# Decoder layer on eight cores: other orders in openings and pairs, a folded mixing matrix, fp32 products and unread products on TensorE

**Profiler page.** One profiled execution on the slowest core, in us unless ns is written; L12 is line 12 of the kernel. 1 busy time (PEld: TensorE's weight loads), 2 busy tenths in 40 slices (PEclk: granted clock), 3 DMA queues, 4 the chain that ended last, 5 costly groups with the idle time before them and its releaser, 6 DMA issues.

```text
span 210.8 us, 3794 instructions; the slowest of 8 cores (205.0 to 210.8 us)
## 1 busy us (share of the span) xinstructions
PE 189.0 (90%) x1436; PEld 143.4 (68%) x1436; DVE 143.0 (68%) x347; ACT 109.0 (52%) x223; POOL 32.5 (15%) x48
## 2 busy tenths in 40 slices
PE   0398999999999999999999989959999999999960
PEld 0276978787998889788998867624555555656740
DVE  0307666878885958477897667865888898362484
ACT  3319947465616361444323334654787777585332
POOL 8100392000000660000000030860000000000000
PEclk9999999999999999999999999975999999999997
DMA  5996097000020399206000042022000000000002
GB/s 89 259 145 253 0 313 312 5 0 2 7 96 0 68 123 131 79 3 249 0 5 0 0 91 61 0 75 67 13 0 5 1 7 2 1 3 0 0 0 99
DMA packets 9058, 13.52 MB, mean 64 GB/s; under 512 B 1232, under 2 KB 6032, under 8 KB 9040
## 3 DMA queue, kind: packets, MB, share of 16 engines
q1 hardware_dynamic: 8480, 12.88, 23.8%
q0 software_dynamic: 128, 0.26, 1.5%
q10 hardware_dynamic: 432, 0.13, 0.3%
HBM read 9.57 MB, written 0.52 MB: 48 GB/s over the span
## 4 chain that ended last, share of the span: by engine, by line
PE 69%; DVE 12%; DMA 7%; ACT 4%; POOL 3%; issue 2%; SPq 0%; DVEq 0%; POOLq 0%; ACTq 0%
PE ps_PJ L230 16%; PE ps_OA L521 8%; PE ps_T L230 7%; PE ps_T L510 5%; PE ps_S L230 4%; PE ps_S L491 4%; PE ps_S L309 3%; DMA arena<-in_w_vg 3%; DMA arena<-in_w_qo 3%; PE ps_PJ L510 2%; PE ps_OA L349 2%; PE ps_OB L349 2%; DMA arena<-arena 2%; PE ps_PJ L491 2%; PE ps_OB L322 2%
## 5 line engine op out<-in xcount | busy, mean ns | idle before, releaser
L1089 DVE TENSOR_REDUCE rowmax<-ps_S 128x1 f32<-128x512 f32 x43 | 28.2, 683 | 7.3 <-PE ps_S L491 7.2
L890 ACT ACTIVATE arena<-ps_T 128x512 f32<-128x512 f32 x33 | 18.5, 595 | 5.1 <-PE ps_T L510 5.1
L491 PE MATMUL ps_S<-keys_area,arena 96*128 96x512 bf16 x43 | 16.7, 399 | 0.8 <-DMA arena<-arena 0.4
L510 PE MATMUL ps_T<-arena,keys_area 98*128 98x256 bf16 x86 | 16.6, 283 | 0.6 <-DMA arena<-mrow 0.4
L764 ACT ACTIVATE arena<-ps_PJ 128x512 f32<-128x512 f32 x16 | 9.7, 606 | 12.8 <-PE ps_PJ L230 12.8
L230 PE MATMUL ps_T<-wvg_hi,ta_hi 128*128 128x512 f32 x18 | 7.7, 429 | 8.8 <-DVE wvg_lo L941 8.8
L1089 DVE TENSOR_REDUCE rowmax<-ps_PJ 128x1 f32<-128x512 f32 x21 | 14.3, 682 | 1.1 <-PE ps_PJ L491 1.1
L230 PE MATMUL ps_PJ<-ta_hi,wqk_hi 128*128 128x512 f32 x32 | 14.1, 439 | 0.9 <-DVE wqk_lo L941 0.9
L946 DVE SCALAR_TENSOR_TENSOR arena<-arena 128x512 f32<-128x512 f32 x16 | 11.1, 692 | 4.1 <-ACT arena L765 3.9
L521 PE MATMUL ps_OA<-arena,v 128*32 128x256 f32 x176 | 13.8, 408 | 0.0
L714 POOL MEMSET keys_area<- 2x8192 bf16 x1 | 6.9, 6919 | 37.3 <-DVE wqk_lo L941 37.3
(11 more groups left out here) (254 smaller groups left out, 513.7 us busy)
## 6 DMA issues: line engine op xcount, KB each, us to landing
keys_area<-arena SPq DMA_DIRECT2D x12, 128.0 KB, 6.0
arena<-arena SPq DMA_DIRECT2D x22, 64.0 KB, 2.5
keys_area<-in_w_vg SPq DMA_DIRECT2D x2, 512.0 KB, 8.2
keys_area<-in_w_qk SPq DMA_DIRECT2D x2, 512.0 KB, 8.7
arena<-in_w_out SPq DMA_DIRECT2D x2, 512.0 KB, 5.1
arena<-in_dft SPq DMA_DIRECT2D x1, 768.0 KB, 5.1
arena<-in_x_turned SPq DMA_DIRECT2D x2, 256.0 KB, 5.3
arena<-in_w_vg SPq DMA_DIRECT2D x2, 256.0 KB, 6.7
```

The lines of the kernel that those rows point to most:

```text
L491: pe.matmul(ps[bank][:], qs[0:STACK, h, t * P:(t + 1) * P], ks[0:STACK, h, :], start=True, stop=True).then_inc(full_dve[bank], 1)
L510: last = pe.matmul(ps[bank][:, e * HALF:(e + 1) * HALF], ks[0:STACK + 2, h, kt * P:(kt + 1) * P], qs[0:STACK + 2, h, u * HALF:(u + 1) * HA ...
L890: act.activation(probs[n % 3][:, 2 * jj:2 * jj + 2, :], ps[bank][:].rearrange("p (h t) -> p h t", h=2), ACT.Exp).then_inc(evacuated[bank], 1)
L1089: dve.tensor_reduce(dst, ps[bank][:], X, ALU.max).then_inc(evacuated[bank], 1)
```

**Old kernel.**

| what | value |
|---|---|
| median of 3 runs | 212.97 us (212.24 to 236.04) |
| profiled execution: time | 212.61 us |
| profiled execution: span of the slowest core (core 0) | 210.8 us |
| spans of cores 0 to 7 | 210.8, 205.0, 208.3, 210.8, 210.0, 209.9, 207.3, 208.0 us |
| mean granted TensorE clock of cores 0 to 7 | 0.978, 0.999, 0.978, 0.978, 0.982, 0.970, 0.981, 0.992 |
| busy on core 0: TensorE, VectorE, ScalarE, GpSimd | 189.0, 143.0, 109.0, 32.5 us |
| chain that ended last | PE 69%, DVE 12%, DMA 7%, ACT 4%, POOL 3%, issue 2% |

**Task.**

```python
# x: 8 x 512 x 256, ctx: 8 x 512 x 256, all fp32
def attn(x):                      # 16 heads of 64, causal linear attention
    q, k, v = split(x @ w_qkv); gate = sigmoid(x @ w_gate)
    q, k = elu(q) + 1, elu(k) + 1
    out = (causal(q k^T) v) / (sum of the same weights + 1e-6) * gate
    return out @ w_out
def xattn(x, ctx):                # 16 heads of 16, softmax over 512 keys
    q, k, v = x @ W_q + b_q, ctx @ W_k + b_k, ctx @ W_v + b_v
    return softmax(q k^T / 4) v @ W_o + b_o
def ffn(x):                       # equals x @ M + bias, M made of w_real, w_imag
    return real(ifft(fft(x) @ (w_real + i w_imag))) + bias
x = layernorm(x + attn(x))
x = layernorm(x + xattn(x, ctx))
x = layernorm(x + ffn(x))
```

**Modification.** TensorE's opening starts with the products that need only high parts. In each pair the keys are turned first, the states are formed before the next projections, and ScalarE splits weights at another place; the last pair's projected sums stay in PSUM, with the residual added there. The mixing matrix comes from weights folded by symmetry on GpSimd, with half the table; its residual is added as an identity. Query projections go tile by tile. GpSimd does the second group of maxima before it adds the bias to x, and this group's place on TensorE is one step later. `unread_keys` makes bf16 products of the keys whose result nothing reads. In the tail the bias is two fp32r rows, half 0 is mixed in pieces, and half 1 is projected and mixed by fp32 products of the whole values, without high and low parts.

```diff
...
-        MAXIMA_STEPS = {4 * grp - 4: grp for grp in range(1, NG)}
+        MAXIMA_STEPS = {1: 1, **{4 * grp - 4: grp for grp in range(2, NG)}}
         TURN_STEPS = {**{4 * grp + 6: grp for grp in range(NG - 2)}, 4 * NG - 3: NG - 2}
         QUERY_BANKS = [(PJ0, PJ1), (PJ0, OA)]
-        MIX_AFTER = 11
+        LATE_QUERIES_AFTER = {5: 0, 8: 1}
...
+            def project_queries(u, m):
+                bank = QUERY_BANKS[u][m]
+                claim(bank)
+                cols = slice(m * P, (m + 1) * P)
+                for c in range(NC):
+                    if m == 0:
+                        turned_bank, use = x1_turned[u, c]
+                        pe.wait_ge(evacuated[turned_bank], use)
+                    last = three(ps[bank][:, 0:HALF], [h[:, c, cols] for h in weight(WQ)],
+                                 [h[:, c, u * HALF:(u + 1) * HALF] for h in tb], c == 0, c == NC - 1)
+                last.then_inc(queries_projected, 1)
...
+            def add_bias(sums, bias, begins=True):
                 for bank, col in sums:
-                    pe.matmul(ps[bank][:, col:col + C], ones_row[:], bias, start=col == 0, stop=False,
-                              skip_group_check=True)
+                    last = pe.matmul(ps[bank][:, col:col + C], ones_parts, bias, start=begins and col == 0,
+                                     stop=not begins, skip_group_check=True)
+                if not begins:
+                    last.then_inc(full_dve[bank], 1)
...
             def contributions(p):
-                claim(OB)
+                bank, base = states_at(p)
+                claim(bank)
...
-            for c in range(NC):
-                pe.wait_ge(w_lo_done, VG0[c] + 1)
-                for t, bank in enumerate(FIRST_VALUES):
-                    last = three(ps[bank][:], [h[:, c, t * P:(t + 1) * P] for h in ta],
-                                 [wvg_hi[:, c, 0, :], wvg_lo[:, c, 0, :]], c == 0, c == NC - 1)
-                    if c == NC - 1:
-                        last.then_inc(full_act[bank], 1)
+            def values_product(c, t, bank, i, j):
+                return pe.matmul(ps[bank][:], ta[i][:, c, t * P:(t + 1) * P], (wvg_hi, wvg_lo)[j][:, c, 0, :],
+                                 start=c == i == j == 0, stop=c == j == 1, skip_group_check=True)
+            pe.wait_ge(w_hi_done, VG00 + 1)
+            for t, bank in enumerate(FIRST_VALUES):
+                values_product(0, t, bank, 0, 0)
+            pe.wait_ge(w_lo_done, XT0 + 1)
+            for t, bank in enumerate(FIRST_VALUES):
+                values_product(0, t, bank, 1, 0)
+            pe.wait_ge(w_lo_done, VG00 + 1)
+            for t, bank in enumerate(FIRST_VALUES):
+                values_product(0, t, bank, 0, 1)
+            pe.wait_ge(w_lo_done, VG01 + 1)
+            for t, bank in enumerate(FIRST_VALUES):
+                values_product(1, t, bank, 0, 0)
+                values_product(1, t, bank, 1, 0)
+                values_product(1, t, bank, 0, 1).then_inc(full_act[bank], 1)
...
             for p in range(PAIRS):
                 last_pair = p == PAIRS - 1
                 for side in range(2):
                     pe.wait_ge(evacuated[PJ[side]], qk_use[p, side])
+                turn_keys(p)
                 pair_scores(p)
                 if not last_pair:
+                    contributions(p)
                     pe.wait_ge(w_lo_done, QK[(p + 1) // 2] + 1)
                     project_qk(p + 1, 0)
                 else:
-                    project_late(0)
-                contributions(p)
+                    evacuated_last(T1)
+                    pe.wait_ge(w_lo_done, OUT1 + 1)
+                    project_late(0, False)
+                    contributions(p)
                 if not last_pair:
                     project_qk(p + 1, 1)
-                else:
-                    project_late(1)
                 for g, t in values_in(p)[:1]:
                     pe.wait_ge(w_lo_done, (VG01, VG1, VG2, VG3)[g] + 1)
                     values_gate(g, t, VALUES_BANKS)
                 if p >= 1:
                     turn_og(p - 1)
-                claim(OA)
-                evacuated_last(S0, S1)
-                attend(p, 0, OA, 0)
-                pe.wait_ge(state_ready, p + 1)
+                if last_pair:
+                    claim(OA)
+                    evacuated_last(S0, S1)
+                    attend(p, 0, OA, 0)
+                    add_residual(X1_SUMS[0], 0, False)
+                    pe.wait_ge(state_ready, p + 1)
+                else:
+                    evacuated_last(S0, S1)
+                    pe.wait_ge(state_ready, p + 1)
+                    attend(p, 0, OA, 0)
                 attend(p, 1, OA, 2 * V1).then_inc(full_dve[OA], 1)
                 for g, t in values_in(p)[1:]:
                     values_gate(g, t, VALUES_BANKS)
-                attend(p, 2, OB, 3 * V1)
-                attend(p, 3, OB, 5 * V1).then_inc(full_dve[OB], 1)
+                if not last_pair:
+                    claim(OB)
+                attend(p, 2, OB, late_tiles_at(p))
+                attend(p, 3, OB, late_tiles_at(p) + 2 * V1).then_inc(full_dve[OB], 1)
...
+            def mix_matrix(d):
                 if d == 0:
-                    pe.wait_ge(evacuated[SPECTRUM_BANKS[s]], spectrum_use[s])
-                    if s == 0:
-                        claim(T1)
+                    claim(MIX)
+                    evacuated_last(SPECTRUM)
                 for f in range(NC):
-                    last = pe.matmul(ps[T1][:, d * C:(d + 1) * C], specT[:, s, f, d * P:(d + 1) * P],
-                                     table[:, tab, f, :], start=(d == s == f == 0), stop=(s == f == 1),
+                    last = pe.matmul(ps[MIX][:, d * C:(d + 1) * C], waves[:, f, d * P:(d + 1) * P],
+                                     spectrum_rows[:, f, :], start=(d == f == 0), stop=(f == NC - 1),
                                      skip_group_check=True)
-                if s == d == 1:
-                    last.then_inc(full_act[T1], 1)
-            begin_x1(0)
+                last = pe.matmul(ps[MIX][:, d * (C + P):d * (C + P) + P], ident, ident_mixed[:], start=False,
+                                 stop=True, skip_group_check=True)
+                if d == NC - 1:
+                    last.then_inc(full_act[MIX], 1)
+            def unread_keys(count, bank=SPECTRUM):
+                for _n in range(count):
+                    pe.matmul(ps[bank][:], ks[0:STACK, 0, 0:P], ks[0:STACK, 0, :], start=True, stop=True)
             evacuated_last(T1)
+            project_into(X1_SUMS[0], 0, PAIRS - 2, ta, 0)
             turn_og_half(0)
+            claim_sums(X1_SUMS[1])
+            add_residual(X1_SUMS[1], 1, True)
             turn_og_half(1)
-            pe.wait_ge(w_lo_done, OUT1 + 1)
-            last_out_project(0)
-            begin_x1(1)
-            last_out_project(1)
-            pe.wait_ge(four_landed, 32)
-            spectrum(0, 0, 0)
+            evacuated_last(OG_BANKS[0])
+            project_into(X1_SUMS[0], 0, PAIRS - 1, ta, 1, stop=True)
+            project_late(1, True)
+            project_into(X1_SUMS[1], 1, PAIRS - 2, ta, 0)
+            evacuated_last(OG_BANKS[1])
+            project_into(X1_SUMS[1], 1, PAIRS - 1, ta, 1, stop=True)
             turn_x1(0)
-            spectrum(0, 0, 1)
+            pe.wait_ge(spec_folded, 1)
+            spectrum(0)
             pe.wait_ge(w_lo_done, QO + 1)
-            for c in range(NC):
-                project_queries(0, c)
-            spectrum(0, 1, 0)
-            spectrum(0, 1, 1)
-            spectrum(1, 0, 0)
-            spectrum(1, 0, 1)
+            project_queries(0, 0)
+            spectrum(1)
+            project_queries(0, 1)
+            mix_matrix(0)
             turn_x1(1)
             pe.sem_inc(residual_free, 1)
-            spectrum(1, 1, 0)
+            mix_matrix(1)
+            pe.wait_ge(keys_stacked[0], ALL_TERMS)
+            unread_keys(3)
+            evacuated_last(T0)
...
+            def add_whole(sums, i, w, c):
+                pe.wait_ge(evacuated[turned[c][0]], turned[c][1])
+                bank, col = sums[i]
+                last = pe.matmul(ps[bank][:, col:col + C], whole_turned[:, c, i * P:(i + 1) * P], w[:, c, :],
+                                 start=False, stop=c == NC - 1, skip_group_check=True)
+                if c == NC - 1:
+                    last.then_inc(full_dve[bank], 1)
...
+            def mix_late():
                 for i in range(2):
                     for c in range(NC):
-                        add_turned(OUT_SUMS[u], i, (mix_hi, mix_lo), u, c)
-            pe.wait_ge(rows_landed, 32)
+                        add_whole(OUT_SUMS[1], i, w_spec[:, 3], c)
             pe.wait_ge(filled, 8)
             for i in range(AHEAD):
                 scores_by_query(i)
                 if i == FIRST_MAXIMA_AFTER:
                     max_rows(0)
-                if i == 0:
-                    spectrum(1, 1, 1)
```

(165 more changed lines are left out.)

177 lines of the change are left out of this document (96 added, 81 removed).

**Effect.** The kernel now needs 4.1% less time.

| what | before | after |
|---|---|---|
| median | 212.61 us (209.25 to 236.04, 4 runs) | 202.16 us (201.81 to 202.33, 4 runs) |
| profiled execution: time, span of the slowest core | 212.61, 210.8 us | 202.03, 200.2 us (core 6) |
| clock, lowest to highest core | 0.970 to 0.999 | 0.990 to 0.999 |

The ratio is 0.9591, 95% interval 0.9472 to 0.9709: the kernel is about 4% faster. Executions over 1.5% above a kernel's fastest count as slow and are left out of ratios, here 212.97 and 236.04 us. Ratios of the experiments are to those, so they are not to be compared with 0.9591; their times are to be compared with 202.16 us, since the body of stage 2, which no experiment on the changed kernel touches, took 42.7 us in all of them.

The account below looks back on a forecast made before the run. The prediction took TensorE to bound stages 1 and 2, with gains only at four places where it waits. Terms of -1.5, -1.5, -2, -2 and -1.5 us summed to -8.5 us, giving 204.5 us, range 200 to 209.5.

Parts of the forecast that it names:

- four places where TensorE waited: Opening, handover, start of stage 2 and tail: the waits where the prediction placed all gains, -8.5 us in sum.
- the opening of stage 2: Start of stage 2: early second maxima, about -2 us; full clock afterwards, about -2 us on the slow cores.
- the stand: Start of stage 2: TensorE stands while GpSimd does bias and low part before the second maxima; maxima first, about -2 us.
- The step that expects the full clock: Start of stage 2: without the stand and with unread products between scores, full clock, about -2 us on slow cores.
- Opening of stage 1: Start on high parts alone, 0.70 us earlier, and earlier split of query and key weights against 0.92 us idle: about -1.5 us.
- Handover: First query tile no longer waits for second's products or other half's statistics; two VectorE additions go: about -1.5 us.
- Tail: fp32 bias products (1.06 us), residual products and one low-part subtraction leave the path: about -1.5 us.
- fp32 products of whole values: Tail: claimed to take about as long as the three products they replace.
- Pairs: Stage 1: TensorE has hardly a gap, so no gain was forecast; the new order was named as a risk.
- the risk that states before projections would wait for VectorE: Pairs: 1 us waits in each of 7 lower the clock; 216 us with other gains halved; slower had chance 0.04.
- the 5.8 us between cores 0 and 1: Start of stage 2: core 1, at a clock of 0.999, took 5.8 us less than core 0; cited for the clock gain.

**Why the kernel became faster, and where the prediction was right and wrong.**

The kernel went from 212.61 to 202.16 us (ratio 0.9591, 0.9472 to 0.9709). The prediction said 204.5 us, with a range of 200 to 209.5 us, from four places where TensorE waited, 8.5 us in all. The time lies in the range and the largest gain is where it was expected. In the mean of the cores the four places gave 8.1 us of the 8.5 us, and 1.4 us came from the pairs, which the prediction put at nothing. That the sum comes so near is in part luck, as the terms below were off by up to 1.1 us either way.

**Main cause: the opening of stage 2, 3.7 of 9.5 us (mean of the cores).** Before, GpSimd added a bias to x (2.35 us) and split the mixing matrix (1.26 us) before the second group of row maxima. TensorE stood 1.4 us for them on every core, and on six of eight its clock fell to the 1.2 GHz level for 3.4 or 6.8 us. The prediction had 2 us for the stand and 2 us for the clock. The traces give another split. The stand was 1.4 us long, and with the maxima put first in the kernel before, 0.5 us of it stayed: the stretch took 21.0 us, against 21.9 us on the two cores whose clock had been kept, so the order itself gives 0.9 us. The fall cost 3.0 us on a core that it struck fully (24.9 against 21.9 us), 1.9 us in the mean of the cores. The last 0.9 us, from 21.0 to 20.1 us, came with the rest of the change; fewer products between the score tiles is the likely reason, not shown alone. So the step that failed is the sizing of this term: the stand was put at twice its worth, the clock too low for the slow cores, and a third part was missing.

The step that expects the full clock, once the stand is gone and unread products lie between the scores, held, and the runs show that both halves of it are needed. In all four executions of the changed kernel no core of 32 had a mean clock below 0.99. Without the unread products it was 19 of 32, and the time was 205.11 us. With the maxima put first in the kernel before and nothing else changed it was still 23 of 80, against 44 of 88 in the kernel before, and the time was 211.64 us, 1.9 us less (where in the kernel it fell in those executions is not on record). With the maxima put last again in the changed kernel it was 32 of 32: the stand grew to 4.1 us, the stretch from 20.1 to 25.9 us and the time to 208.38 us. There the unread products were worth nothing (25.7 us for the stretch without them).

**Opening of stage 1: predicted -1.5 us, measured -1.9 us.** Starting on high parts lets the first product begin 0.7 us earlier behind its weights (0.68 us in place of 1.4 us on every core, and 1.4 us again with the old opening put back). Splitting the first query and key weights before the first values are evacuated removed a wait of 0.92 us, and with the old opening put back this stretch grew by 1.1 us. Both steps were right. The remaining 0.1 us is not explained; the landing of the weights scatters by 3 us between cores.

**Handover: predicted -1.5 us, measured -1.0 us.** The first query tile no longer waits for the second tile, and two additions on VectorE went. Part of that was only moved: the last pair became 0.4 us longer, and the residual of the first half is now added in it (0.92 us of the chain). No run took this apart.

**Tail: predicted -1.5 us, measured -1.3 us.** Of this, 0.5 us lie ahead of the last turned-back sums: where fp32 bias products took 1.06 us on the chain, three mixing products now take 0.56 us. The stretch behind the last turned-back sums became 0.8 us shorter. The prediction took fp32 products of whole values to cost as much as the three they replace. The twelve fp32r products of half 1 had taken 1.69 us on the chain (0.97 and 0.72 us for six each); the four fp32 ones take 1.99 us at the full clock. This is hidden, since VectorE has to finish the scales of half 0 first, at 193.7 us, and TensorE is done at 193.81 us. But the clock was left out of that step: without the unread products in the tail it fell before or during the mixing, on core 0 the four products took 2.96 us and came back onto the chain, and this stretch took 12.4 us, longer than the 12.0 us before the change. It gains only with unread products in it.

**Pairs: predicted nothing, or up to 7 us lost, measured -1.4 us.** The prediction called stage 1 bound by TensorE with hardly a gap, so that nothing could be won, and saw in the new order only the risk that states before projections would wait for VectorE. There was no such wait: the only one for VectorE, up to 0.5 us in the last pair, is for its masked scores. A unit that is busy for 30.0 of 30 us can still be made faster by order: the same products took 5.06 us in the old order and 4.88 us in the new one, and with the old order put back the changed kernel took 203.84 us, with 1.3 us more in the pairs. Two other things went into the 1.4 us. In the sixth pair TensorE had waited 0.2 to 0.6 us on most cores for ScalarE, which was splitting weights ahead of the keys; with the split at its new place this pair took 13.6 us in place of 14.1 us even in the old order. And in the profile of the kernel before, the granted clock of cores 4 to 7 was 0.81 for 5 to 9 us from 22 to 26 us on, which made the first pair 0.2 us longer in the mean; the change has no part in that. Against these, the first and the last pair became 0.3 us longer each with either order.

**The body of stage 2, -0.7 us.** The 0.5 us of it at its end are counted with the tail above. The other 0.2 us came in the kernel before with early maxima too (43.4 to 43.1 us) and are counted with the opening of stage 2.

**The slowest core.** The time is that of the slowest of eight. Before, the cores' spans were 205.0 to 210.8 us, after 198.1 to 200.2 us. In each of 18 executions of the kernel before beside the experiments, at least two cores of eight had a mean clock below 0.99. So the slowest core will as a rule have been one of these, and the metric bore the whole 3 us of a fall where the mean of the cores bore only a part. The prediction read the 5.8 us between cores 0 and 1 as such a loss; 2.8 us of them are the later start of core 0 (8.8 against 6.0 us), and 2.9 us the opening of stage 2.

**What to carry to other kernels.**

Look first for what stands in the written order of a side engine ahead of a small result that the main engine needs: two large operations of GpSimd, needed much later, cost nearly 6 us in the changed kernel, more than the stand before had shown. When you take filler work away from TensorE, look at the granted clock afterwards, on all cores and in all executions, as one profiled execution can be a lucky one; if it dips on some of them, short products that nothing reads can be cheaper than the gaps, but not in place of removing a real stand. And a full row of busy TensorE is no proof of a floor: group products of the same kind and see whether the pieces get shorter.

**What the runs showed of the hardware.**

- TensorE's clock fell without any long wait. In the changed kernel without unread products, with waits of at most 0.4 us each and 3.38 and 3.46 us busy in windows of 4 us, it went to 0.63 and then 0.50 on one core, while another core of the same execution, busy for 3.37 and 3.24 us of the same windows, kept 1.00. What decides between them was not found.
- The Trainium skill, page "TensorE: Matmul & The Clock Gate", section "What's actually happening", says that the gate's ratio takes just two values. In all falls of stage 2 and the tail the traces agree: windows that lie wholly in a fall read 0.50, the ones between, 0.52 to 0.87, straddle a change, and bf16 score tiles started every 0.43 or every 0.22 us. But there was a third value: in the profile of the kernel before, cores 4 to 7 were granted 0.81 for 5.3 or 9.5 us from 22 to 26 us on. This window of core 4 lies wholly in it:

```profile
24.00:28.00 4.00, 4.00 (x23) 3.60 (x23) 3.00 (x5) 2.36 (x5) 3.71 (x5) 0.81 0.46 165
```

- Within a stand of 4.1 us the clock fell 1.1 us after its start (core 6 of the changed kernel with late maxima) and stayed down for 10.2 us, of which TensorE was busy for the last 7 us. Score tiles came every 0.43 us in them and every 0.22 us after. A stand of 1.4 us, the same on eight cores, was met by a fall on six and by none on two.
- The order of fp32 and fp32r products changed their time by 0.18 us of 5 us in a pair, with no wait in the profile.
